# Decay rows loaded below the diagonal into a tile of their own, and z's first half gated ahead of x's convolution, in a Mamba-2 and quantised-FFN kernel

### Which function is being tuned?

```python
zxbcdt = hidden_states @ in_proj_w.T
gate = zxbcdt[..., :DIN]
xBC = silu(conv(xBC) + conv_b)          # x, B, C, causal, 4 taps
L = jnp.exp(segment_sum(Ac))            # exp(cumsum_i - cumsum_j) for j <= i, else 0
Gm = jnp.einsum('bcihn,bcjhn->bhcij', C, B)
Y_diag = jnp.einsum('bhcij,bcjhd->bcihd', Gm * L, xs)
Y_off = ...                             # C times the states carried from chunk to chunk
y = (Y_diag + Y_off) + D_res
y = y * silu(gate)
return rmsnorm_by_group(y) * norm_w @ out_proj_w.T
```

### Which lines change?

The exponents now stay in one tile `em`. The raw rows go into a separate tile `rows`, whose untouched parts were filled once with -1e30; four DMAs per pair write to each block of 32 partitions only those columns that start at its own block. (The triangle inside a 32 x 32 block is zeroed by the scores, which were masked before.) POOL's masking goes. The running sums lie in DRAM as four blocks of 32 positions. SP issues the row loads at another place: after the `yoff` loads, when the exponents of the current pair are done. PE computes z's second half after the product L960, and ACT gates z's first half ahead of x's silu.

```diff
-        em = [sb(f"em{s}", [P, 2, SEQ]) for s in range(2)]
+        em = sb("em", [P, 2, SEQ])
+        rows = sb("rows", [P, SUB, 2, NCH, CH // SUB])
...
-            sp.dma_start(acs_d, em[1][:, 1, :]).then_inc(scratch_out, 16)
-            def load_rows(slot, q):
-                sp.dma_start(em[slot][:, :, :], acs_d[bass.ds(q * 2, 2), :].unsqueeze(0).to_broadcast([P, 2, SEQ])).then_inc(rows_in, 16)
+            parts = em[:, 1, :].rearrange("p (c b i) -> p c b i", b=SUB, i=SP_ROWS)
+            for b in range(SUB):
+                sp.dma_start(acs_d[b], parts[:, :, b, :]).then_inc(scratch_out, 16)
+            def load_rows(q):
+                for b in range(SUB):
+                    src = acs_d[b:, bass.ds(q * 2, 2), :, :].rearrange("b h c i -> b (h c i)")
+                    dst = rows[b * SP_ROWS:(b + 1) * SP_ROWS, b:, :, :, :].rearrange("p b h c i -> p b (h c i)")
+                    sp.dma_start(dst, src.unsqueeze(0).to_broadcast([SP_ROWS, SUB - b, 2 * SEQ // SUB])).then_inc(rows_in, 16)
...
-                        sp.wait_ge(ydiag, START + q)
-                        load_rows((par + 1) % 2, (q + 1) % PAIRS)
                         sp.wait_ge(y_summed, START + q)
                         (two yoff loads)
+                        sp.wait_ge(e_ready, q * 2 + 2)
+                        load_rows((q + 1) % PAIRS)
...
+            eng.memset(rows[:, :, :, :, :], FAR).then_inc(mask_step, 1)
...
                         split_lo(1, slot_no(g, p) + 1)
-                        mask_rows((par + 1) % 2)
                         split_lo(0, slot_no(g, p) + 1)
...
-                                e = em[par][:, h, c * CH:(c + 1) * CH]
-                                ins = eng.activation(e, e, ACT.Exp, bias=...)
+                                cs = slice(c * CH, (c + 1) * CH)
+                                ins = eng.activation(em[:, h, cs].rearrange("p (b i) -> p b i", b=SUB), rows[:, :, h, c, :], ACT.Exp, bias=...)
...
+                        act.wait_ge(ydiag, START + q)
                         decays(0)
+                        act.wait_ge(res_added, START + q + 1)
                         tap(0)
...
-                        silu(x_next, conv_no(g, p))
                         act.wait_ge(y_gated, START + q)
                         for half in range(2):
                             act.wait_ge(proj[0], slot_no(g, p) * 2 + half + 1)
                             eng.activation(zs[...half...], ft[...half...], ACT.Silu).then_inc(z_ready, 1)
+                            if half == 0:
+                                silu(x_next, conv_no(g, p))
...
-                        project(ps_t, 0, slot_no(g, p))
+                        project(ps_t, 0, slot_no(g, p), (0,))
                         pe.wait_ge(s_step, q * 13 + 13)
                         (L960: products of states and C, into fn)
                         ins.then_inc(yoff_done, 1)
+                        project(ps_t, 0, slot_no(g, p), (1,))
                         pe.wait_ge(m_ready, q * 2 + 2)
```

More of the change, by code:

```diff
@@ L35 @@
 FAR = -1e30
+SUB = 4
+SP_ROWS = CH // SUB
 INV_W = HID * HID // QUANT_GROUP // P
@@ L116, in mamba_ffn_kernel @@
         ecs_d = nc.dram_tensor("exp_cumsum", [HEADS, SEQ], F32, kind="Internal").ap()
-        acs_d = nc.dram_tensor("cumsum_rows", [HEADS, SEQ], F32, kind="Internal").ap()
+        acs_d = nc.dram_tensor("cumsum_rows", [SUB, HEADS, NCH, SP_ROWS], F32, kind="Internal").ap()
         inv_d = nc.dram_tensor("inverse_scales", [HID // QUANT_GROUP, HID], F32, kind="Internal").ap()
@@ L146, in mamba_ffn_kernel @@
         x_turned, xs_ready = sem("x_turned"), sem("xs_ready")
-        rows_masked, e_ready, yoff_in = sem("rows_masked"), sem("e_ready"), sem("yoff_in")
+        e_ready, yoff_in = sem("e_ready"), sem("yoff_in")
         z_ready, states_ready, s_step = sem("z_ready"), sem("states_ready"), sem("s_step")
@@ L234, in _ @@
             sp.dma_start(vec_d, tt).then_inc(scratch_out, 16)
-            sp.wait_ge(scratch_out, 48)
-            load_rows(0, 0)
+            sp.wait_ge(scratch_out, 16 * (SUB + 2))
+            sp.wait_ge(mask_step, 6)
+            load_rows(0)
             with sp.Fori(0, GROUPS) as g:
@@ L272, in _ @@
                 sp.dma_start(out.rearrange("(i p) o -> p i o", p=P)[:, i, :], acc[:, i, :]).then_inc(out_done, 16)
-            sp.wait_ge(rows_masked, PAIRS + 1)
+            sp.wait_ge(rows_in, 16 * SUB * (PAIRS + 1))
             sp.wait_ge(out_done, 8 * 16)
@@ L348, in _ @@
             split_lo(0, 2)
[L350 to L357, removed]
             with pool.Fori(0, GROUPS) as g:
@@ L362, in _ @@
                         p = pp * 2 + par
-                        pool.wait_ge(rows_in, (q + 2) * 16)
                         split_lo(1, slot_no(g, p) + 1)
-                        mask_rows((par + 1) % 2)
                         split_lo(0, slot_no(g, p) + 1)
@@ L451, in _ @@
             act.wait_ge(dt_step, 2)
-            eng.activation(te, em[1][:, 1, :], ACT.Exp, scale=-1.0).then_inc(dt_act, 1)
+            eng.activation(te, em[:, 1, :], ACT.Exp, scale=-1.0).then_inc(dt_act, 1)
             act.wait_ge(par_in, 80)
@@ L478, in _ @@
             for c in range(NCH):
[L479 to L483, removed]
+                eng.activation(xs[:, c, :], em[:, 1, c * CH:(c + 1) * CH], ACT.Exp, scale=-1.0,
+                               bias=em[:, 1, c * CH + CH - 1:c * CH + CH]).then_inc(dt_act, 1)
+            eng.activation(dec_end[:, :], em[:, 1, CH - 1::CH], ACT.Exp).then_inc(dt_act, 1)
+            eng.activation(zs[:, :], em[:, 1, :], ACT.Exp).then_inc(dt_act, 1)
             silu(xT[0], 0)
@@ L505, in _ @@
                         act.wait_ge(vec_in[par], (g * (PPG // 2) + pp + 1) * 16)
-                        act.wait_ge(rows_masked, q + 1)
+                        act.wait_ge(rows_in, (q + 1) * 16 * SUB)
                         def decays(h):
                             for c in range(NCH):
-                                e = em[par][:, h, c * CH:(c + 1) * CH]
-                                ins = eng.activation(e, e, ACT.Exp, bias=v[:, NEG_ACS + 2 * c + h:NEG_ACS + 2 * c + h + 1])
+                                cs = slice(c * CH, (c + 1) * CH)
+                                ins = eng.activation(em[:, h, cs].rearrange("p (b i) -> p b i", b=SUB), rows[:, :, h, c, :], ACT.Exp, bias=v[:, NEG_ACS + 2 * c + h:NEG_ACS + 2 * c + h + 1])
                             ins.then_inc(e_ready, 1)
@@ L519, in tap @@
                                 act.wait_ge(cpar_in[(1 + par) % 2], (g * 5 + pp + (3 + par) // 2 + 1) * 16)
-                                act.wait_ge(res_added, START + q + 1)
                             first_tap(x_next, fa, half, cp)
+                        act.wait_ge(ydiag, START + q)
                         decays(0)
+                        act.wait_ge(res_added, START + q + 1)
                         tap(0)
@@ L646, in step @@
                 dve.wait_ge(dt_step, dtn[0])
-            e0, e1 = em[1][:, 0, :], em[1][:, 1, :]
-            dt, soft = sqs[:, :], em[0][:, 0, :]
+            e0, e1 = em[:, 0, :], em[:, 1, :]
+            dt = sqs[:, :]
             dve.wait_ge(proj[0], 2)
@@ L661, in _ @@
             step(eng.tensor_tensor(tu, tu, ysq[:, :], ALU.mult))
-            step(eng.tensor_tensor(soft, yoff[:, :], tu, ALU.subtract))
-            step(eng.scalar_tensor_tensor(out=dt, in0=e0, scalar=0.0, in1=soft, op0=ALU.max, op1=ALU.add))
+            step(eng.tensor_tensor(tu, yoff[:, :], tu, ALU.subtract))
+            step(eng.scalar_tensor_tensor(out=dt, in0=e0, scalar=0.0, in1=tu, op0=ALU.max, op1=ALU.add))
             step(eng.tensor_scalar(e0, dt, exp_a[:, 0:1], -1.0, ALU.mult, ALU.mult))
@@ L666, in _ @@
                 cs = slice(c * CH, (c + 1) * CH)
-                eng.tensor_tensor_scan(em[1][:, 1, cs], ones[:, :], em[1][:, 0, cs], 0.0, ALU.mult, ALU.add).then_inc(dt_step, 1)
+                eng.tensor_tensor_scan(em[:, 1, cs], ones[:, :], em[:, 0, cs], 0.0, ALU.mult, ALU.add).then_inc(dt_step, 1)
             dtn[0] += NCH
@@ L742, in scores @@
                             dve.wait_ge(e_ready, q * 2 + h + 1)
-                            eng.scalar_tensor_tensor(out=em[par][:, h, :], in0=em[par][:, h, :], scalar=1.0, in1=g_T[:, :],
+                            eng.scalar_tensor_tensor(out=em[:, h, :], in0=em[:, h, :], scalar=1.0, in1=g_T[:, :],
                                                      op0=ALU.min, op1=ALU.mult).then_inc(m_ready, 1)
@@ L899, in turn_table @@
                     if kind < 3:
-                        src = (em[1][:, 1, c * CH:(c + 1) * CH], sqs[:, c * CH:(c + 1) * CH], xw[:, c, :])[kind]
+                        src = (em[:, 1, c * CH:(c + 1) * CH], sqs[:, c * CH:(c + 1) * CH], xw[:, c, :])[kind]
                         ins = eng.transpose(dst, src, ident[:, :])
@@ L969, in _ @@
                                 hs = slice(h * HEAD_DIM, (h + 1) * HEAD_DIM)
```

(2 more changed lines are left out.)

### What did one profiled run look like?

One profiled execution on the slowest core, in us unless ns is written; L12 is line 12 of the kernel. 1 busy time (PEld: TensorE's weight loads), 2 busy tenths in 40 slices (PEclk: granted clock), 3 DMA queues, 4 the chain that ended last, 5 costly groups with the idle time before them and its releaser, 6 DMA issues.

```text
span 1780.1 us, 33149 instructions
## 1 busy us (share of the span) xinstructions
PE 1635.3 (92%) x9952; PEld 1395.3 (78%) x9952; DVE 1408.9 (79%) x2261; ACT 989.3 (56%) x2002; POOL 1032.1 (58%) x574
## 2 busy tenths in 40 slices
PE   3599899999999899999899899998999998998999
PEld 3487778877788777877788777887788777887777
DVE  4779985899849996699857998499966998579984
ACT  3546663576536663466635765266744766357651
POOL 2828781488607784188724787067840887247870
PEclk9699999999999999999999999999999999999999
DMA  4044331143303332043311442133420433113411
GB/s 159 39 168 128 105 115 54 57 141 116 101 15 105 134 127 65 19 137 105 115 54 52 134 128 85 32 105 109 141 76 9 141 112 110 59 52 134 128 63 47
DMA packets 77421, 168.18 MB, mean 94 GB/s; under 512 B 28896, under 2 KB 28896, under 8 KB 68960
## 3 DMA queue, kind: packets, MB, share of 16 engines
q1 hardware_dynamic: 77408, 168.02, 29.0%
HBM read 162.64 MB, written 5.34 MB: 94 GB/s over the span
## 4 chain that ended last, share of the span: by engine, by line
PE 32%; DVE 30%; issue 17%; ACT 17%; SPq 1%; DMA 1%; ACTq 1%; DVEq 1%; POOL 0%; POOLq 0%
PE ps L1003 20%; DVE xT L614 13%; DVE em L743 8%; PE ps L831 8%; ACT em L513 7%; DVE st L759 7%; ACT L504 4%; ACT zs L541 3%; ACT w_hi L402 2%; PE ps L885 1%; DVE st L751 1%; PE ps L850 1%; DMA xT<-q_scale_dram 1%; PE ps L987 1%; SPq L213 1%
## 5 line engine op out<-in xcount | busy, mean ns | idle before, releaser
L299 POOL TENSOR_TENSOR w_lo<-w_raw,w_hi 128x512 fp32r<-128x512 f32 x150 | 194.8, 1302 | 637.1 <-ACT w_hi L402 454.5
L831 PE MATMUL ps<-xn_hi,w_hi 128*128 128x512 f32 x1184 | 477.0, 403 | 35.7 <-POOL w_lo L299 19.5
L831 PE MATMUL ps<-xn_hi,w_lo 128*128 128x512 f32 x1184 | 464.8, 393 | 0.0
L831 PE MATMUL ps<-xn_lo,w_hi 128*128 128x512 f32 x1184 | 463.7, 392 | 0.0
L743 DVE SCALAR_TENSOR_TENSOR em<-em,g_T 128x1024 f32<-128x1024 f32 x128 | 327.9, 2562 | 68.7 <-ACT em L513 68.7
L513 ACT ACTIVATE em<-em,vec 128x128 f32<-128x128 f32 x1024 | 312.1, 389 | 2.5 <-POOL em L353 2.5
L614 DVE SCALAR_TENSOR_TENSOR xT<-ps,cpar,xT 128x512 f32<-128x512 f32 (+3 forms) x390 | 290.8, 746 | 9.3
L831 PEld LDWEIGHTS ps<-xn_hi,w_hi 128*128 128x128 f32 x1184 | 223.8, 189 | 81.3 <-issue 38.2
L831 PEld LDWEIGHTS ps<-xn_hi,w_lo 128*128 128x128 f32 x1184 | 223.6, 189 | 49.3
L831 PEld LDWEIGHTS ps<-xn_lo,w_hi 128*128 128x128 f32 x1184 | 224.3, 189 | 43.1
L412 ACT ACTIVATE xT<-xT 128x1024 f32<-128x1024 f32 x65 | 68.7, 1057 | 298.9 <-DVE xT L614 298.9
(11 more groups left out here) (143 smaller groups left out, 2530.3 us busy)
## 6 DMA issues: line engine op xcount, KB each, us to landing
em<-cumsum_rows SPq DMA_DIRECT2D x65, 1024.0 KB, 4.8
w_raw<-w_in_dram SPq DMA_DIRECT2D x150, 256.0 KB, 3.4
yoff<-exp_cumsum SPq DMA_DIRECT2D x128, 224.0 KB, 3.6
wo_raw<-w_out_dram SPq DMA_DIRECT2D x64, 256.0 KB, 2.6
pair_vectors<-ys SPq DMA_DIRECT2D x1, 2112.0 KB, 7.2
vec<-pair_vectors SPq DMA_DIRECT2D x64, 33.0 KB, 2.6
acc<-x_dram SPq DMA_DIRECT2D x2, 1024.0 KB, 6.8
out_dram<-acc SPq DMA_DIRECT2D x8, 256.0 KB, 2.0
```

The source lines that it names most:

```text
L299: eng.tensor_tensor(w_lo[slot][:, :], w_raw[slot][:, :], w_hi[slot][:, :].bitcast(F32), ALU.subtract).then_inc(lo_ready[slot], 1)
L831: ins = eng.matmul(dst[:, h, :], w[slot][:, kt * P:(kt + 1) * P], a[:, kt, h * HALF:(h + 1) * HALF], start=(kt == 0 and n == 0), stop=(kt ...
```

### How fast was the old version?

| what | value |
|---|---|
| median of 3 runs | 1781.29 us (1781.1 to 1783.97) |
| profiled execution: time, span | 1781.85 us, 1780.1 us |
| PE busy | 1635.3 us, 92% |
| DVE, ACT, POOL busy | 1408.9 (79%), 989.3 (56%), 1032.1 us (58%) |
| one projection, 24 matmuls (chain of waits, at 112.34) | 5.46 us |
| first exponents' product in two adjacent pairs starts | 586.60, 605.46 and 624.25 us |
| exponents of the pair at 605.46, second half (ACT L513) | 605.92 us, for 2.44 us |
| masking of one pair's rows (POOL L353), 65 of them | 2.86 us each |
| broadcast of rows: size, issue to landing | 1024 KB, 4.8 us |
| broadcast of rows issued; projections' weights issued after it | 600.26; 606.89 us |
| granted PE clock | 0.989 of full |

### Faster or slower?

New time over old: 1.0224, so slower.

The changed kernel takes 1821.5 us (median of 4, 1820.53 to 1823.37), the kernel before 1781.19 us. The ratio is 1.0224, with a 95% interval of 1.0206 to 1.0242: 40 us slower, where 26 us less were forecast.

What follows compares the result with a forecast made beforehand. The prediction took a loop of DVE and ACT to bound each pair, with two other loops near; 18.4 instead of 18.8 us, 0.4 us less in each of 64 pairs, 26 us, gives 1755 us, range 1736 to 1788.

Steps and rivals of the forecast that it cites:

- the weights' delay: Weight loads queue behind four row DMAs, landing near 615 instead of 611; x's silu on time to 0.6 us late.
- a loop of DVE and ACT: DVE and ACT take turns through taps, silus, weight split, table and exponents; a pair took 18.8 us before.
- The loop over PE: States ready after 8.0 us, then PE matmuls and DVE's residual, xs and xw: 18.0 to 18.3 us, near the period.
- z's half off ACT's loop: One half of z's silu moves into ACT's idle time, taking 0.53 us out of the DVE and ACT loop.
- Their removal brings little directly: POOL's masking of 2.86 us and the row broadcast lie outside the DVE and ACT loop; little direct gain.
- The case named on the other side: Weights 1.5 us later, ACT 1.2 us late, or PE's stall passed on: 0.7 us more a pair, 1826 us; slower 0.17.
- the closing stages: The stages between groups of pairs, bound by PE, were to stay as they were.

### Why was the prediction wrong?

**The main cause.** The change made SP wait for the current pair's exponents and then issue four row loads before the next pair's weight loads. ACT's wait for the weight rose from 106.8 to 404.7 us. With only the row loads moved behind the weight loads, the kernel took 1774.1 us instead of 1821.5, less than the 1781.2 before the change. The second cause is z's second half of matmuls, now between the product of states and C (L960) and the diagonal product: with only PE's order put back the kernel took 1784.8 us. With both undone it took 1755.0 us, 67 us less, so the two overlap. In the trace the pairs are bound now by one of these paths, now by the other, often by both in turn, at 19.3 us on average where 18.8 us were before.

**The step that failed: the weights' delay, reckoned as x's silu "from on time to 0.6 us late", and so at next to nothing.** The delay was laid on top of a loop of DVE and ACT, when it closed one of its own: ACT's exponents, SP's issues, the weight's transfer, then ACT's splits, table and silus, then the next exponents. What ACT loses there, the next weights lose too. Summed round, it was 19.33 us in a pair whose chain held nothing else, with a transfer of 4.25 us; with PE's order put back it ran at 17.9 to 18.6 us where the transfer took 2.8 to 4.0 us. So it is costly where the transfer is slow or PE makes a part of it late. The sizes in a pair followed in the trace (DVE's first product at 607.98): the prediction had the weights land 9.5 us after the first product starts, and they came after 10.3 us (618.24). x's silu started 1.8 us after the last tap. 0.3 us of that is what the prediction's own terms give, 0.7 us the later landing, and 0.8 us comes from DVE's second product, which had become shorter (1.22 instead of 1.94 us), so that the taps were done sooner and ACT was missed sooner.

**The loop over PE, 18.0 to 18.3 us: mis-sized, the second step that failed.** Its terms as written add up to 17.9 us, at full clock and with nothing late. In the same pair it took 20.0 us, from one first product of DVE to the next, and it was what that pair waited for. The states were ready after 8.2 us, nearly as reckoned, but PE stood still for 2.1 us until then and ran at a granted clock of 0.81 behind it. L960 and z's second half, up to the start of the diagonal product, took 6.1 us instead of 4.4, and DVE waited 2.5 us for that product. With PE's order put back alone the kernel took 37 us less; with the row loads also behind the weight loads it gave 19 us (1774.1 to 1755.0). With the old rows the same order was harmless (1727.0 without, 1724.0 with): the first product was short there, and PE never waited over 0.5 us for the states.

**z's half off ACT's loop: right in kind, too small.** The prediction took 0.53 us a pair from it. ACT's order alone, on the kernel before, brought 1727.0 us, 55 us less, or 1.2 us a pair (18.83 to 17.60). The term that was missing: ACT's exponents come early enough for DVE's first product to start ahead of POOL's gating product, and it then lasts 1.2 instead of 3.3 us; the second product goes from 2.1 to 3.2 us. In the changed kernel the gain came in part at most: the first product still took 3.3 us in 36 of the 64 pairs.

**"Their removal brings little directly", said of POOL's masking: not tested alone, but it isn't without effect.** Beside ACT's new order the masking holds up a DVE instruction by 0.75 us, and with that POOL's gating starts behind DVE's first product in every pair that has one beside the other. With the masking removed and the row loads behind the weight loads, POOL is first again in 24 of 64 pairs, and the kernel took 1774.1 us. An unneeded POOL product of 1.6 us in the masking's place left that so (1773.1 us), and one of 1.9 us put DVE first in all pairs (1692.2 us). Those 81 us lie in the pairs (18.69 to 17.33 us, without the first of each group) and, for 18 us, in shorter closing stages. What this order costs in the changed kernel as it stands isn't shown.

**The case named on the other side: near by luck.** 1826 us was given for weights that land 1.5 us later than reckoned, ACT 1.2 us late net, or PE's stall passed on, with 0.7 us more in each pair. Two of the three came, ACT's lateness and PE's stall, and the measured time is 4.5 us away. But the pairs lost 0.5 us, not 0.7, and 16 us came in the closing stages and the pairs behind them, which the prediction had left as they were. It was taken for the unlikely case. It was also not seen that the causes would hide each other: the 55 us from ACT's order were there to be had, and the new row loads, their place in the queue and the masking's removal together cost 97 us against the kernel with only both orders changed (1724.0 to 1821.5).

### What carries over to other kernels?

When a DMA is moved in an in-order queue, write down what it waits for and what is issued behind it, and follow that round until it meets itself; a closed loop that binds sets the period by its whole sum, not by how late it makes one consumer. Where several loops come near the period, as here at 18 to 19 us, sum each at its worst: one that is late makes the others late, and undoing one shows only part of the cost. Where a DVE and a POOL instruction of two SBUF operands start within some tenths of a microsecond of each other, look which is first in each pair: it can be worth more than the work that a change removes. Before work is removed from an engine that seems idle enough, look whom it holds up now; its absence can change the order of others. And when a run is to take one cause away, look in its trace whether it did.

### What did the runs show of the hardware?

A DVE product of two SBUF operands and POOL's gating product shut each other out for the whole instruction. POOL first: POOL's product runs from 605.28 for 2.40 us, to 607.68, and DVE's, started at 605.46, ends at 608.76, that is 1.08 us after it; alone it takes 1.2 us. DVE first: DVE's product runs from 611.84 to 613.07, and POOL's, started at 611.97, ends at 615.31, 2.24 us later, against 2.40 alone. This held without exception: in the 11 kernels traced, DVE's first product lasted over 3 us each time it started 0.09 to 0.24 us behind the gating product (278 times), and 1.2 us each time it started 0.04 us or more ahead of it or had none beside it (426 times). The waiting time is counted as busy, so DVE's "mean ns of one" hides it. One pair of instructions doesn't go by the starts in the profile: with the longer idle product, DVE's second product starts at 635.28, 0.06 us behind POOL's sum of squares, and yet takes 1.22 us, and POOL's sum 3.52 us; at such distances the order in the trace isn't sure. The products that read PSUM and SBUF (the taps, the residual) keep their length, 2.3 and 1.3 us, whatever POOL does (all 64 residuals take 1.26 to 1.28 us in the changed kernel and in four others looked at). Beside POOL's masking, which reads one operand from SBUF, DVE's product that makes the low part of an output weight (wo_lo) took 1.49 instead of 0.74 us too. The Trainium skill, "SBUF — State Buffer", section "SBUF: two separate sides", says this of the port pair that DVE and GpSimd share: it is an exclusive lock, which the one that starts first keeps for its whole instruction, and for DVE ops with two SBUF inputs it counts against a GpSimd op that reads SBUF. These traces agree, by the numbers above.

PE's clock: after a standstill of 2.10 us ahead of L960 (at 616.18) the matmuls took 0.63 instead of 0.39 us for about 2.5 us, and the granted clock from 616 to 625 us was 0.81. After another of 2.13 us (ahead of 655.77) they stayed at 0.40 us. With only the row loads moved, a standstill of 1.84 us was followed by matmuls of 0.63 us as well. Over the profiled spans the clock was 0.975 and 0.969 in the changed kernel and with the row loads moved, which have these standstills, and 0.988 to 0.990 in the kernel before, in the changed kernel with both the row loads and PE's order put back, and in the kernel before with PE's and ACT's orders as changed.

Four row loads cost SP 1.9 us of issuing, and 2.7 to 2.9 us from the first of them to the weight's load behind them, though they move less (640 KB a pair) than the one load of 1024 KB before, which took 0.33 us to issue.
